# A windowed vision tower on one core: fewer idle products ahead of the router, and another order of work and queues at the end

### What is the reference?

```python
h = tok_ref(x, ...)                        # shifted-window attention, x is (4, 64, 56, 56)
h = h + attn_ref(layernorm(h), Wq, Wk, Wv) # attention over the 3136 tokens of an image
h = h + ffn_ref(layernorm(h), ...)

def ffn_ref(x, Wr, br, W1, b1, W2, b2, gamma, beta):   # x is (4, 3136, 64), 8 experts
    logits = mean(x, axis=1) @ Wr + br                 # one row of logits for each image
    r = softmax(logits)
    loads = r.sum(axis=0) * (N / B)
    r = softmax(r * where(loads > capacity, capacity / loads, 1.0))
    top_w, top_i = top_k(r, 2); top_w = softmax(top_w)
    y = W2[e] @ gelu(W1[e] @ x + b1[e]) + b2[e]        # the two chosen experts of the image
    return layernorm(sum(top_w * y) + x) * gamma + beta
```

### What was edited?

`keep_warm` ahead of the router's sums of the last unit runs 7 products where it ran 18. At the end, GpSimd takes the roots of units 18 and 19 before it scales and adds unit 17. VectorE then finishes unit 19 and after it unit 18, which GpSimd finished before. The store of unit 19 is issued by ScalarE, that of unit 18 by SyncE. ScalarE issues the bands of units 16 and 19, SyncE those of units 17 and 18.

```diff
--- before.py
+++ after.py
@@ -276,6 +276,8 @@
             "out_normed",
             "out_ready",
             "out_stored",
+            "last_out_ready",
+            "last_tokens_out0", "last_tokens_out1",
             "image_head_loaded",
             "image_loaded0", "image_loaded1",
             "tokens_out0", "tokens_out1",
@@ -483,6 +485,10 @@
             return (out[b].rearrange("(a i b j) c -> a b i (j c)", a=NW, i=WS, b=NW)[a_],
                     tok[b].rearrange("(n i j) c -> n i (j c)", i=WS, j=WS)[a_ * NW:(a_ + 1) * NW])
 
+        def unit_rows(u):
+
+            return tok[u // UPB].rearrange("(t p) c -> p t c", p=128)[:, u % UPB * UT:u % UPB * UT + UT, :]
+
         def out_bank(kind, i, n, part=0):
 
             return bank[bank_of[kind, i, n, part]]
@@ -527,18 +533,23 @@
                     sp.dma_start(chosen[:, 2 * b + k, :], experts[bass.ds(e, 1)].rearrange("e p c -> p (e c)")).then_inc(S[f"expert_loaded{b}"], 16)
 
             def bands(u):
-                sp.wait_ge(S[f"tokens_out{u % 2}"], 16 * (u // 2 + 1))
-                for a_ in band_rows(u)[0::2 if u == UNITS - 1 else 1]:
+                if u < UNITS - 2:
+                    sp.wait_ge(S[f"tokens_out{u % 2}"], 16 * (u // 2 + 1))
+                else:
+                    sp.wait_ge(S["last_tokens_out0"], 16)
+                for a_ in band_rows(u):
                     dst, src = band(u // UPB, a_)
                     sp.dma_start(dst, src).then_inc(S["out_stored"], 16)
 
-            for u in range(UNITS):
+            for u in range(UNITS - 2):
                 sp.wait_ge(S["out_ready"], u + 1)
-                dst = tok[u // UPB].rearrange("(t p) c -> p t c", p=128)[:, u % UPB * UT:u % UPB * UT + UT, :]
-                sp.dma_start(dst, yo[u % 2]).then_inc(S[f"tokens_out{u % 2}"], 16)
-                if 1 <= u < UNITS - 1:
+                sp.dma_start(unit_rows(u), yo[u % 2]).then_inc(S[f"tokens_out{u % 2}"], 16)
+                if 1 <= u < UNITS - 3:
                     bands(u - 1)
-            bands(UNITS - 1)
+            sp.wait_ge(S["last_out_ready"], 2)
+            sp.dma_start(unit_rows(UNITS - 2), yo[UNITS % 2]).then_inc(S["last_tokens_out0"], 16)
+            for u in (UNITS - 3, UNITS - 2):
+                bands(u)
             sp.wait_ge(S["out_stored"], 16 * B * NW)
 
         NW1 = 16
@@ -663,10 +674,13 @@
                 g.tensor_tensor(yo[u % 2], y3, h[:, unit_tiles(u), :], ALU.add).then_inc(S["out_ready"], 1)
                 g.wait_ge(S["out_ready"], u + 1)
 
-            for u in range(UNITS):
+            for u in range(UNITS - 2):
                 root(2 * UNITS + u, ln_s3[u % 2])
                 if u >= 1:
                     out_rest(u - 1)
+            root(3 * UNITS - 2, ln_s3[UNITS % 2])
+            root(3 * UNITS - 1, ln_s3[1 - UNITS % 2])
+            out_rest(UNITS - 3)
 
 
         @block.scalar
@@ -834,9 +848,16 @@
                 if u + 2 < UNITS:
                     input_t_copy(u + 2)
             sums_copy(UNITS - 1)
-            for u in (UNITS - 2, UNITS - 1):
-                a.wait_ge(S[f"tokens_out{u % 2}"], 16 * (u // 2 + 1))
-                for a_ in band_rows(u)[1::2] if u == UNITS - 1 else band_rows(u):
+            a.wait_ge(S["last_out_ready"], 1)
+            a.dma_start(unit_rows(UNITS - 1), tk(ln_c3[1])).then_inc(S["last_tokens_out1"], 16)
+            for u in (UNITS - 4, UNITS - 1):
+                if u == UNITS - 1:
+                    a.wait_ge(S["last_tokens_out0"], 16)
+                    a.wait_ge(S["last_tokens_out1"], 16)
+                else:
+                    a.wait_ge(S["tokens_out1"], 16 * (u // 2))
+                    a.wait_ge(S["tokens_out0"], 16 * (u // 2 + 1))
+                for a_ in band_rows(u):
                     dst, src = band(B - 1, a_)
                     a.dma_start(dst, src).then_inc(S["out_stored"], 16)
 
@@ -1129,7 +1150,7 @@
                 t.matmul(bank[4][0:64, 384 + b:385 + b], acc3[:, b, :], ones[:, 0:1], start=True, stop=True)
             for i in range(TILES):
                 if i == TILES - UT:
-                    keep_warm(bank[2], 18)
+                    keep_warm(bank[2], 7)
                     t.wait_ge(S["expert_input_ready"], UNITS)
                 l = t.matmul(bank[4][0:64, 383 + B:384 + B], x3[:, (B - 1) * TILES + i, :], ones[:, 0:1], start=i == 0, stop=i == TILES - 1)
             l.then_inc(S["router_step_tensor"], 1)
@@ -1599,14 +1620,19 @@
                 v.tensor_scalar(var, q, 1.0 / C, EPS, ALU.mult, ALU.add).then_inc(S["variance_ready"], 1)
                 if u >= 1:
                     norm_tail(u - 1)
+            gains = bc(gar[:, :].rearrange("p (o c) -> p o c", o=1), [128, UT, C])
             u = UNITS - 1
-            norm_tail(u)
+            y3, y = tk(ln_q[:, :]), ln_s3[1][:, 4 * UT:5 * UT]
+            v.wait_ge(S["root_ready"], 3 * UNITS)
+            ch(v.tensor_tensor(y3, tk(ln_c3[1]), bc(y.rearrange("p (t o) -> p t o", o=1), [128, UT, C]), ALU.mult))
+            ch(v.tensor_tensor(y3, y3, gains, ALU.mult))
+            v.tensor_tensor(tk(ln_c3[1]), y3, h[:, unit_tiles(u), :], ALU.add).then_inc(S["last_out_ready"], 1)
+            u = UNITS - 2
+            y3 = tk(y2[0])
             v.wait_ge(S["out_normed"], u + 1)
-            y3 = tk(y2[u % 2])
-            ch(v.tensor_tensor(y3, y3, bc(gar[:, :].rearrange("p (o c) -> p o c", o=1), [128, UT, C]), ALU.mult))
-            v.wait_ge(S[f"tokens_out{u % 2}"], 16 * (u // 2))
-            v.wait_ge(S["out_ready"], u)
-            v.tensor_tensor(yo[u % 2], y3, h[:, unit_tiles(u), :], ALU.add).then_inc(S["out_ready"], 1)
+            ch(v.tensor_tensor(y3, y3, gains, ALU.mult))
+            v.wait_ge(S["tokens_out0"], 16 * (u // 2))
+            v.tensor_tensor(yo[0], y3, h[:, unit_tiles(u), :], ALU.add).then_inc(S["last_out_ready"], 1)
 
 
 _W = ["x", "wts", "Wq", "Wk", "Wv", "Wr", "br", "experts", "gamma", "beta", "cst"]
```

### What does the profiler show before the change?

One profiled execution on the slowest core, in us unless ns is written; L12 is line 12 of the kernel. 1 busy time (PEld: TensorE's weight loads), 2 busy tenths in 40 slices (PEclk: granted clock), 3 DMA queues, 4 the chain that ended last, 5 costly groups with the idle time before them and its releaser, 6 DMA issues.

```text
span 1004.5 us, 29039 instructions
## 1 busy us (share of the span) xinstructions
PE 928.3 (92%) x11923; PEld 608.8 (61%) x11923; DVE 745.8 (74%) x1588; ACT 655.4 (65%) x1428; POOL 213.5 (21%) x287
## 2 busy tenths in 40 slices
PE   4589999858999999999999999999999999999992
PEld 3477778634566666666666666666666666775651
DVE  6479999977777787777877787778777877513875
ACT  3479889713666666666666666666666666754881
POOL 3336665540000000000000000000000000010896
PEclk9799999966999999999999999999999999989996
DMA  9650000000000000000000000000000000001234
GB/s 155 72 67 4 4 4 4 4 1 2 2 1 2 2 2 1 2 1 2 2 1 2 2 2 1 2 1 2 2 2 1 2 2 1 2 1 43 65 97 101
DMA packets 48746, 16.71 MB, mean 17 GB/s; under 512 B 44200, under 2 KB 48360, under 8 KB 48616
## 3 DMA queue, kind: packets, MB, share of 16 engines
q1 hardware_dynamic: 48192, 14.28, 8.9%
q10 hardware_dynamic: 424, 0.58, 0.2%
HBM read 11.51 MB, written 6.49 MB: 18 GB/s over the span
## 4 chain that ended last, share of the span: by engine, by line
PE 82%; DVE 7%; issue 3%; ACT 3%; SPq 2%; POOL 2%; DMA 1%; ACTq 0%; DVEq 0%; POOLq 0%
PE banks L1100 26%; PE bank L1082 22%; PE bank L1022 7%; PE banks L1082 4%; ACT scr L731 2%; PE bank L1182 2%; PE bank L925 2%; DVE scr L1445 2%; PE banks L888 2%; PE bank L1011 2%; PE bank L1171 1%; DVE scr L1368 1%; PE bank L943 1%; PE banks L1171 1%; PE banks L1096 1%
## 5 line engine op out<-in xcount | busy, mean ns | idle before, releaser
L785 ACT ACTIVATE scr<-bank,sc 128x320 f32<-128x320 f32 (+1 forms) x816 | 369.0, 540 | 139.6 <-PE bank L1082 134.7
L1445 DVE TENSOR_REDUCE scr<-bank 128x1 f32<-128x512 f32 x517 | 325.0, 683 | 51.2 <-PE bank L1022 43.1
L1100 PE MATMUL banks<-scr,xv 128*64 128x320 f32 (+1 forms) x1920 | 303.8, 430 | 0.0
L1082 PE MATMUL bank<-scr,xt 128*64 128x320 f16 (+1 forms) x3264 | 270.4, 298 | 0.4 <-DVE scr L1457 0.4
L1082 PEld LDWEIGHTS bank<-scr,xt 128*64 128x64 f16 x3264 | 185.2, 110 | 68.0 <-issue 14.9
L612 POOL TENSOR_TENSOR ln_s<-ln_s,nhalf 128x5 f32<-128x5 f32 x50 | 59.3, 1186 | 560.1 <-DVE ln_s L1241 482.9
L1100 PEld LDWEIGHTS banks<-scr,xv 128*64 128x64 f32 x1920 | 129.9, 137 | 67.8 <-issue 9.9
L1022 PE MATMUL bank<-xt,scr 64*128 64x512 f16 x517 | 95.8, 393 | 5.7 <-DVE scr L1445 5.7
L785 ACT ACTIVATE scr<-banks,sc 128x320 f32<-128x320 f32 (+1 forms) x144 | 77.8, 541 | 25.8 <-PE banks L1082 25.2
L1368 DVE TENSOR_SCALAR scr<-scr,cs 128x320 f32<-128x320 f32 x160 | 71.2, 492 | 1.3 <-ACT scr L710 1.3
L1473 DVE RECIPROCAL scr<-bank 128x2 f32<-128x2 f32 (+1 forms) x33 | 5.7, 172 | 84.4 <-PE bank L1058 84.4
(11 more groups left out here) (254 smaller groups left out, 1309.7 us busy)
## 6 DMA issues: line engine op xcount, KB each, us to landing
scr<-in_x SPq DMA_DIRECT2D x6, 756.0 KB, 8.6
tokens<-scr SPq DMA_DIRECT2D x20, 160.0 KB, 2.1
out<-tokens SPq DMA_DIRECT2D x52, 56.0 KB
scr<-in_experts SPq DMA_DIRECT2D x8, 129.0 KB, 2.1
scr<-in_x SPq DMA_DIRECT2D x2, 476.0 KB, 8.0
scr<-in_x SPq DMA_DIRECT2D x2, 280.0 KB, 6.4
cs<-in_cst ACTq DMA_DIRECT2D x1, 342.0 KB, 4.7
wt<-in_wts SPq DMA_DIRECT2D x1, 299.0 KB, 4.4
```

The source lines that it names most:

```text
L785: a.activation(p32[g % NP][:, HF * hf:HF * hf + half(i)], out_bank("E", i, k, hf)[:, 0:half(i)], ACT.Exp, scale=sc[:, 1:2]).then_inc(S["ex ...
L1082: l = t.matmul(bk_[64 * side:64 * side + 64, 0:n], xt[:, c0:c0 + 64], q[i % 3][:, n * hf:n * hf + n], start=j == 0, stop=j == 1)
L1100: l = t.matmul(bank[4][64 * hf:64 * hf + 64, 0:half(i)], xv[:, kt, :], p32[s % NP][:, HF * hf:HF * hf + half(i)], start=k == 0, stop=k == ...
L1445: v.tensor_reduce(mxk[i % 2][:, n // NKC, k:k + 1], out_bank("M", i, n, side)[:, 0:KC], AX.X, ALU.max).then_inc(S["job_used"], 1)
```

### How long did it take before?

| what | value |
|---|---|
| median of three runs | 1006.76 us (1002.76 to 1008.26) |
| the profiled execution's own time | 1006.3 us |
| its span | 1004.5 us |
| mean granted TensorE clock | 0.964 |
| TensorE, VectorE, ScalarE, GpSimd busy | 92%, 74%, 65%, 21% of the span |
| share of TensorE in the chain that ended last | 82% |
| the sums over the last unit (L1134 x10) begin | 906.08 us |
| the logits product L1137 begins; the product L1140 after the first softmax begins | 907.08 us; 908.83 us |
| the first expert weights land, first expert product begins | about 917.0 us |
| one unit on GpSimd in `out_rest`: L660, then L663 | 0.85 us, 0.98 us |

### What was expected?

The prediction took both changed places, the router and the end, to lie on the path that sets the end. 1006.8 less 2.1 less 1.5 gave about 1003.1 us; it predicted 1003 us, between 999.5 and 1006.5.

### Did it help?

Change in run time: -0.2%.

| | before | changed |
|---|---|---|
| median of 20 runs | 1004.53 us (1002.09 to 1008.26) | 1003.19 us (1000.46 to 1005.49) |
| ratio, 95% interval | | 0.998 (0.9971 to 0.999) |
| profiled execution's span | 1004.5 us | 1001.5 us |

What follows compares the result with a forecast made beforehand.

Steps and rivals of the forecast that it cites:

- within 0.5%: Whole kernel: the time changes by no more than 0.5% either way, chance 0.69; faster by more 0.27, slower by more 0.04.
- The forecast for the end: End of the kernel: earlier last root and bands issued from SyncE and ScalarE bring the last issue forward, 1.5 us less.
- its steps: End: root near 990.4 not 992.43, VectorE's last unit near 994.4 then 995.5, SyncE's last band about 1001.0 not 1002.56.
- the router's term, "Net: 2.1 us": Router: last sums start about 2.7 us earlier, some 0.5 us given back by slower products behind them; net 2.1 us.
- The first half of it: Router: seven idle products end near 903.35 as the data arrives, so the last sums start about 2.7 us earlier.
- 0.5 us over it: Router: next eight idle products take 2.1 us, not 1.26, overrunning the 1.75 us softmax by some 0.5 us.
- The slower outcome that was named: Router to experts: all 44 later products at lower clock, gates some 3 us late, first expert units slow; about 1009 us.

### Why the prediction came out as it did

The prediction said 1003.1 us, as the sum of 1006.8 less 2.1 us at the router and less 1.5 us at the end (which is 1003.2), and gave "within 0.5%" the best chance. The changed kernel measured 1003.19 us and 0.2% faster. That the time was met so closely is luck: the three runs that the sum started from stood high. Over 20 runs the kernel before has a median of 1004.53 us, not 1006.76, and the gain was forecast too large. The change itself brought about 2.0 us (1.0 to 2.9), where 3.6 were forecast. (Times at the router are counted below from t0, the start of the first reciprocal that closes the last attention unit, each execution's own; each kernel was profiled once.)

**The main cause of the gain is the end, and it needs both of its halves.** From VectorE's addition for the last unit to the end of the span it took 16.09 us before, 14.43 us after, and 14.34 us in a kernel that had the new end with 18 idle products: 1.7 us. In all, four traces with the new end took 14.34 to 14.43 us and the two with the old one 16.09 and 16.29. Timed, the new end with the 18 products was 2.4 us faster than the kernel before (0.9 to 3.8), no less than the whole change. The forecast for the end was 1.5 us, from an earlier root and six bands on each of two queues, and its steps held: last unit's root 2.0 us earlier, as forecast (the measured 3.33 less 1.34 that the whole stage was earlier), VectorE done with unit 18 1.1 us before the time at which unit 19 had been done (forecast 0.9), last band issued 1.8 us earlier (forecast 1.6), and 2.07 us from there to the end where it was 1.94. With the stores and bands put back on the queues of before, the early root gave an end of 17.02 us, worse than before, and the kernel took as long as the kernel before (ratio 1.0006, 0.9993 to 1.0018). With the stores and bands split over the two queues as in the change, and the work in the order of before, the last root behind the older unit's scale and sum, the end took 16.11 us, no gain (ratio 0.9992, 0.9977 to 1.0007). The early root lets ScalarE's queue start 2 us earlier, and that is of use only where ScalarE sends the last unit. The band issues, 0.78 to 0.84 us each and one behind another on a queue, set the end: from 996 to 1000 us of the changed kernel the 16 DMA engines were busy 44% to 56% of the time, so the transfers themselves had room, and SyncE needed 0.83 us a band alone (three in 2.50 us) and 0.84 us beside ScalarE. The Trainium skill, page "DMA: Bandwidth & Descriptors", section "Issuing engines are not separate DMA queues", says that issuing from several engines saves only the issuing sequencer's time, which is usually small beside the transfer itself; here that time is what ends last, with 6 bands in 5.04 us on SyncE while ScalarE issues its own 6 in 5.53.

**The step that failed is the router's term, "Net: 2.1 us".** The first half of it was right: the last sums began 2.57 us earlier from t0 (8.90 and 6.33), against 2.7 forecast. Two sizes behind it were off. The ten sums were given no term, as if they ran as before, but at the lower clock they took 1.23 us, not 0.74. And the eight idle products behind the logits product, which fill TensorE's wait for the softmax, were put 0.5 us over it; the product behind the softmax began 2.38 us after the logits product where it had been 1.75 us, and the logits product itself came 2.10 us earlier, not 2.57. That leaves 1.5 us at the expert loads and at every unit behind them. (The prediction's own 2.7 less 0.5 is 2.2, not 2.1.) The later rise of the clock, t0 + 11.9 in place of 8.6, did not reach the expert stage: the 36 idle products took 5.82 us in place of 5.06, still inside the wait for the experts. The slower outcome that was named, all 44 products and the first expert units at the lower level, did not happen: in each of the eight traces the clock was back at least 4.9 us before the first expert product.

**A second error was to take one trace's overrun for the kernel's.** In the profiled execution of the kernel before, the 18 products held the last sums back by 2.8 us behind the last unit's data (906.08 and 903.31). That execution had the clock fall 1.7 us after t0, early in the forty one-column sums. In the trace of the new end with the same 18 products the clock fell 3.8 us after t0; there the last sums began at 7.37 us and the first expert product at 18.42 us. With seven products the first expert product came at 18.28 to 18.80 us, wherever the clock fell (1.3 to 4.2 us after t0, four executions). So seven products save 1.1 to 1.5 us in the first case and 0.1 us in the second, and with seven products alone 1.0 us (0 to 2.0) was measured. That fits a gain that only some executions have; how often each case comes was not counted. The Trainium skill, page "TensorE: Matmul & The Clock Gate", section "What's actually happening", says that the number of slow products differs between executions of the same kernel, because the clock's monitoring runs freely of the kernel; by that rule a single trace can't price products around a fall of the clock, and the two traces with 18 products agree, with 8.90 and 7.37 us.

That the lower clock is the cause of what was given back shows in the same instructions at both levels: the eight products took 1.26 us at a granted clock of 1.00 and 2.31 us at 0.50, the ten sums 0.74 and 1.23 us. Two more runs bear it out. With four idle products in place of eight behind the logits product the expert loads were issued 0.78 us earlier, though there the 36 products behind them ran longer at 0.50, took 7.25 us, and the first expert product came 0.5 us later after all. With 18 idle products, nine of them between the sums, the clock fell all the same, and the first expert product came 4.5 us later than in the changed kernel.

What is left open: whether another split of the bands would gain without the early root was not run; ScalarE's first three bands, of unit 16, stood behind the store of unit 19 and could have gone out ahead of it. And the traces of before and after differ by 3.0 us and the timed runs by 2.0. What the router gives (0.1 to 1.5 us by the case) can account for it, since 1.7 plus 0.1 to 1.5 is 1.8 to 3.2 us, but so can the spread of t0 itself, 895.97 to 900.06 us over the eight profiled executions.

### What carries over to other kernels?

Price idle work from several executions, or by its distance to the data that the engine waits for: an overrun seen in one trace of a stretch where the clock changes may be that trace's alone. Fewer idle products leave the engine slow for what follows, so add up the small work behind them at the lower level, too. At an end that is made of many small transfers, count the issues on each queue: an earlier result is worth something only if the queue that sends it is free, and a second queue only if its data is there early enough.

### What did the runs show of the hardware?

TensorE's granted clock fell from its upper level of 2.4 GHz to 1.2 GHz while the profile showed the engine busy throughout: 2.00 of 2.00 us at a mean of 0.73, in the forty one-column sums of the changed kernel. It fell also with idle products of 320 columns between such sums: 3.10 of 3.10 us busy at 1.00, then 3.60 of 3.60 us busy at 0.51.

VectorE's product L1627 for unit 19 took 1.14 us, and the one before it of the same shape (L1603, at 989.16) 0.49 us; L1628 took 1.03 us and L1633, also a product with the gains, 0.48 us. The two slow ones began while GpSimd's L671 and L674 ran. The Trainium skill, page "SBUF — State Buffer", section "SBUF: two separate sides", says that a VectorE instruction with two inputs in SBUF and a GpSimd instruction that reads SBUF take a shared port pair in turns, whole instructions at a time. The trace agrees for these two: L1627 ends at 991.44, 0.35 us after L671's end at 991.09, and L1628 at 992.50, 0.35 us after L674's end at 992.15. Beside the small root L623 (989.10 to 990.26, 5 elements a partition) L1603 was not slowed, so not every pair here bears the rule out. VectorE's addition L1615, which has one of its inputs in PSUM, took 0.49 us at 987.07 beside L674 (986.70 to 987.69). No run tried the end without GpSimd's work there.

The first band that ScalarE issues took 1.40 to 1.61 us in the eight traces, and its others 0.78 us. SyncE was issuing too each time, so whether the two disturb each other is not shown.
